# Five key blocks of 118 turned by the DMA, and value products of 256 columns, in a gated cross-attention layer

### What does this kernel compute?

```python
xn = layernorm(ctx, gamma_media, beta_media)        # 77 rows
ln = layernorm(layernorm(x), gamma_lat, beta_lat)   # 512 rows
q = ln @ Wq + bq
kv = concatenate([xn, ln], axis=1) @ Wkv + bkv      # 589 keys
k, v = split(kv, 2, axis=-1)
...
sim = einsum('bhid,bhjd->bhij', q * DH ** -0.5, k)
attn = softmax(sim, axis=-1)
out = einsum('bhij,bhjd->bhid', attn, v)            # then @ Wo + bo, tanh gate, residual
x = x + tanh(g_ffn) * ffn(layernorm(x))             # 9 SwiGLU branches, top 2 of 8 routed
```

### What was edited?

The 589 keys are laid out in five blocks of 118 (the last of 117) where they were four of 128 and one of 77. Each block of halves stays 128 wide; its last 10 columns are zeroed once. The DMA turns all five blocks of both halves. The transposes of the context on TensorE, the copy on ScalarE and their buffers go. The value products take two query tiles at a time, 256 columns.

```diff
+KB = 118
+PADDED = KT * KB
+ABREAST = 2
-        pt = sb("pt", [P, 2, 2 * QT, SEQ], F16)
-        pt_c = sb("pt_c", [CTX, 2, 2, SEQ], F16)
-        ident_h = sb("ident_h", [P, P], F16)
+        pt = sb("pt", [P, 2, 2 * KT, SEQ], F16)
...
-                    sp.wait_ge(weighed, (u - 1) * QT + t + 1)
+                    sp.wait_ge(weighed, (u - 1) * (QT // ABREAST) + t // ABREAST + 1)
...
-                                       halves[:, p, t, 0:QT, :, :].rearrange("q k a c -> q (k a c)")).then_inc(landed[p][t], 16)
+                                       halves[:, p, t, :, :, :].rearrange("q k a c -> q (k a c)")).then_inc(landed[p][t], 16)
...
-            pool.tensor_copy(ident_h[:, :], ident[:, :]).then_inc(consts, 1)
+            pool.memset(halves[:, :, :, :, :, KB:].rearrange("q p t k a c -> q (p t k a) c"), 0.0).then_inc(consts, 1)
...
-                    pool.wait_ge(ctx_turned, u - 1)
-                pool.tensor_scalar(halves[:, p, t, :, 0, :], probs[:, p, t, :, :], scaled[...], 1.0,
+                pool.tensor_scalar(halves[:, p, t, :, 0, 0:KB], probs[:, p, t, :, :], scaled[...], 1.0,
...
-            def keep_context(u, p):
-
-                act.wait_ge(ctx_turned, u + 1)
-                act.wait_ge(weighed, u * QT)
-                act.activation(pt_c[:, p, :, :].rearrange("k a q -> k (a q)"), ps_t[0][0:CTX, :].bitcast(F16),
-                               ACT.Copy).then_inc(ctx_kept, 1)
...
-                dve.scalar_tensor_tensor(halves[:, p, t, :, 1, :], probs[:, p, t, :, :], scaled[...],
-                                         halves[:, p, t, :, 0, :], ALU.mult, ALU.subtract).then_inc(lo_done, 1)
+                dve.scalar_tensor_tensor(halves[:, p, t, :, 1, 0:KB], probs[:, p, t, :, :], scaled[...],
+                                         halves[:, p, t, :, 0, 0:KB], ALU.mult, ALU.subtract).then_inc(lo_done, 1)
...
-            def turn_context(u, p):
-                ...
             def weigh(u, p, t):
...
-                for k in range(QT) if t < QT else [QT]:
+                for i in range(ABREAST):
+                    pe.wait_ge(landed[p][t + i], pair_of(u) * 16 + 16)
+                q = slice(t * P, (t + ABREAST) * P)
+                for k in range(KT):
+                    v_at, dst_at, n = at + k * INNER, to, min(KB, KEYS - k * KB)
...
+                    last = split_product(ps_o[:, bass.ds(dst_at, ABREAST * P)], (v_hi[0:n, v], v_lo[0:n, v]),
+                                         (pt[0:n, p, 2 * k, q], pt[0:n, p, 2 * k + 1, q]), start=False, stop=False)
+                last.then_inc(weighed, 1)
...
                         scores(u + 2, t, t % 2, True)
...
-                    last = weigh(u, p, t)
-                    if t < QT - 1:
-                        last.then_inc(weighed, 1)
-                    if t == 0:
-                        turn_context(u, p)
+                    if t % ABREAST == ABREAST - 1:
+                        weigh(u, p, t + 1 - ABREAST)
...
-                weigh(u, p, QT).then_inc(weighed, 1)
```

More of the change, by code:

```diff
@@ L24 @@
 KT = QT + 1
-PADDED = KT * P
+KB = 118
+PADDED = KT * KB
+ABREAST = 2
 HI_POOL, HI_ACT = (0, 1, 2), [3]
@@ L200, in flamingo_layer @@
         hi_pool, hi_act, lo_done = sem("hi_pool"), sem("hi_act"), sem("lo_done")
-        ctx_turned, ctx_kept = sem("ctx_turned"), sem("ctx_kept")
         landed = [[sem(f"landed{p}{t}") for t in range(QT)] for p in range(2)]
@@ L297, in high @@
                     pool.wait_ge(landed[p][t], u // 2 * 16)
-                    pool.wait_ge(ctx_turned, u - 1)
-                pool.tensor_scalar(halves[:, p, t, :, 0, :], probs[:, p, t, :, :], scaled[:, p * QT + t:p * QT + t + 1], 1.0,
+                pool.tensor_scalar(halves[:, p, t, :, 0, 0:KB], probs[:, p, t, :, :], scaled[:, p * QT + t:p * QT + t + 1], 1.0,
                                    ALU.mult, ALU.mult).then_inc(hi_pool, 1)
@@ L442, in high @@
                     act.wait_ge(landed[p][t], pair_of(u) * 16)
-                    act.wait_ge(ctx_turned, u - 1)
-                act.activation(halves[:, p, t, :, 0, :], probs[:, p, t, :, :], ACT.Copy,
+                act.activation(halves[:, p, t, :, 0, 0:KB], probs[:, p, t, :, :], ACT.Copy,
                                scale=scaled[:, p * QT + t:p * QT + t + 1]).then_inc(hi_act, 1)
-            def keep_context(u, p):
-                act.wait_ge(ctx_turned, u + 1)
-                act.wait_ge(weighed, u * QT)
-                act.activation(pt_c[:, p, :, :].rearrange("k a q -> k (a q)"), ps_t[0][0:CTX, :].bitcast(F16),
-                               ACT.Copy).then_inc(ctx_kept, 1)
             def weights_high(c):
@@ L482, in turn @@
                     exponentials(u + 2, 0, p)
-                keep_context(u, p)
                 if behind:
@@ L498, in _ @@
                         values_high(b * (2 * QT) + (QUERY_JOBS + s * PREP + c),
-                                    b * (KT * INNER) + ((s * PREP + c) // 2 * INNER + c % 2 * SEQ), P, c)
+                                    b * (KT * INNER) + ((s * PREP + c) // 2 * INNER + c % 2 * SEQ), KB, c)
                         if (s, c) in ((0, 2), (1, 2)):
@@ L503, in _ @@
                 at = (n // 2 * KT + QT) * INNER + n % 2 * SEQ
-                values_high(QUERY_JOBS + TOKEN_JOBS + n, at, CTX, n)
+                values_high(QUERY_JOBS + TOKEN_JOBS + n, at, KEYS - QT * KB, n)
             for t in range(QT):
@@ L546, in _ @@
             hidden_high(0, 0, 1)
-            keep_context(UNITS - 1, 1)
             output(1)
@@ L679, in low @@
                 dve.wait_ge(done, u * len(order) + order.index(t) + 1)
-                dve.scalar_tensor_tensor(halves[:, p, t, :, 1, :], probs[:, p, t, :, :], scaled[:, p * QT + t:p * QT + t + 1],
-                                         halves[:, p, t, :, 0, :], ALU.mult, ALU.subtract).then_inc(lo_done, 1)
+                dve.scalar_tensor_tensor(halves[:, p, t, :, 1, 0:KB], probs[:, p, t, :, :], scaled[:, p * QT + t:p * QT + t + 1],
+                                         halves[:, p, t, :, 0, 0:KB], ALU.mult, ALU.subtract).then_inc(lo_done, 1)
             def weights_low(c):
@@ L719, in _ @@
                         values_low(b * (2 * QT) + (QUERY_JOBS + s * PREP + c),
-                                   b * (KT * INNER) + ((s * PREP + c) // 2 * INNER + c % 2 * SEQ), P, c)
+                                   b * (KT * INNER) + ((s * PREP + c) // 2 * INNER + c % 2 * SEQ), KB, c)
             for n in range(MEDIA_JOBS):
                 at = (n // 2 * KT + QT) * INNER + n % 2 * SEQ
-                values_low(QUERY_JOBS + TOKEN_JOBS + n, at, CTX, n)
+                values_low(QUERY_JOBS + TOKEN_JOBS + n, at, KEYS - QT * KB, n)
             row_recip(0, 0)
@@ L911, in split_product @@
                 return pe.matmul(dst, w[1], x[0], start=False, stop=stop)
-            pe.sem_inc(weighed, QT)
+            pe.sem_inc(weighed, QT // ABREAST)
             pe.wait_ge(zeros_ready, 1)
@@ L1016, in weigh @@
-            def weigh(u, p, t):
[L1018 to L1023, removed]
-                for k in range(QT) if t < QT else [QT]:
-                    v_at, dst_at = at + k * INNER, to
+            def weigh(u, p, t):
+                at, to = u * P + seq_of(u, HEADS) * (KT * INNER - INNER), seq_of(u, HEADS) * SEQ + t * P
+                for i in range(ABREAST):
[3 more added lines that the diff above has]
+                    v_at, dst_at, n = at + k * INNER, to, min(KB, KEYS - k * KB)
@@ L1026, in weigh @@
                     if not isinstance(u, int):
                         v_at, dst_at = (pe.snap(a, min_val=0, max_val=top) for a, top in
-                                        ((v_at, V_COLS - P), (dst_at, BATCH * SEQ - (P if t < QT else SEQ))))
+                                        ((v_at, V_COLS - P), (dst_at, BATCH * SEQ - ABREAST * P)))
                     v = bass.ds(v_at, P)
[L1031 to L1037, removed]
@@ L1038, in weigh @@
-                return last
+                    last = split_product(ps_o[:, bass.ds(dst_at, ABREAST * P)], (v_hi[0:n, v], v_lo[0:n, v]),
+                                         (pt[0:n, p, 2 * k, q], pt[0:n, p, 2 * k + 1, q]), start=False, stop=False)
+                last.then_inc(weighed, 1)
             def turn(u, p, ahead=True, between=None):
@@ L1063, in _ @@
                     for c in range(PREP):
-                        values(b * (2 * QT) + (QUERY_JOBS + s * PREP + c), b * KEYS + (s * PREP + c) // 2 * P, P, c % 2, c)
+                        values(b * (2 * QT) + (QUERY_JOBS + s * PREP + c), b * KEYS + (s * PREP + c) // 2 * KB, KB, c % 2, c)
             for n in range(MEDIA_JOBS):
-                values(QUERY_JOBS + TOKEN_JOBS + n, n // 2 * KEYS + SEQ, CTX, n % 2, n)
+                values(QUERY_JOBS + TOKEN_JOBS + n, n // 2 * KEYS + QT * KB, KEYS - QT * KB, n % 2, n)
             for t in range(QT):
@@ L1112, in _ @@
             turn(UNITS - 8, 0)
-            turn(UNITS - 7, 1, between=lambda n: back(0) if n == 1 else None)
```

(5 more changed lines are left out.)

### Where does the old version spend its time?

How to read it: one execution, slowest core, us unless ns; L and a number is a source line. 1 busy time by engine, 2 the same in 40 slices (tenths; PEclk the granted TensorE clock), 3 DMA queues, 4 the chain that set the end, 5 groups by cost and what they waited for, 6 DMA issues and landing times.

```text
span 246.3 us, 6603 instructions
## 1 busy us (share of the span) xinstructions
PE 231.8 (94%) x2212; PEld 152.9 (62%) x2212; DVE 216.9 (88%) x504; ACT 162.5 (66%) x305; POOL 93.3 (38%) x120
## 2 busy tenths in 40 slices
PE   7999999999999999999989899879999999999992
PEld 2845344656777677767757577637757566656562
DVE  2589999999999999999999988982989998878786
ACT  2489799476977777887847776554675655665651
POOL 6500000430444432344429433098665931131310
PEclk9799999999999999999999999999999999999998
DMA  6980000075566676666595559743000000100001
GB/s 225 422 368 3 1 1 0 3 170 128 130 141 145 139 170 140 141 145 134 132 170 128 132 114 144 159 100 85 4 0 3 0 0 0 45 0 0 0 1 43
DMA packets 71546, 23.81 MB, mean 97 GB/s; under 512 B 67758, under 2 KB 71015, under 8 KB 71399
## 3 DMA queue, kind: packets, MB, share of 16 engines
q1 hardware_dynamic: 71328, 23.47, 39.2%
q10 hardware_dynamic: 199, 0.09, 0.1%
HBM read 6.26 MB, written 0.52 MB: 28 GB/s over the span
## 4 chain that ended last, share of the span: by engine, by line
DVE 47%; PE 24%; issue 18%; ACT 6%; POOL 2%; DVEq 2%; ACTq 0%; POOLq 0%
DVE halves L680 15%; DVE w_att L665 11%; DVE x_tok L846 6%; DVE v_lo L823 5%; ACT g_hi L535 4%; PE ps_s L909 3%; PE ps_s L911 2%; PE ps_s L910 2%; PE ps_t L916 2%; POOL halves L299 2%; DVE w_s L688 2%; PE ps_o L909 2%; PE ps_t L909 2%; PE ps_t L911 2%; PE ps_t L910 2%
## 5 line engine op out<-in xcount | busy, mean ns | idle before, releaser
L299 POOL TENSOR_SCALAR halves<-w_att,scaled 128x640 f16<-128x640 f32 x48 | 45.0, 954 | 101.2 <-DVE scaled L674 101.2
L437 ACT ACTIVATE w_att<-w_att,shift 128x589 f32<-128x589 f32 (+1 forms) x64 | 49.9, 781 | 31.4 <-DVE w_att L665 31.3
L680 DVE SCALAR_TENSOR_TENSOR halves<-w_att,scaled,halves 128x640 f16<-128x640 f32 x64 | 58.6, 936 | 1.2 <-POOL halves L299 1.2
L665 DVE TENSOR_SCALAR_CACHE_REDUCE w_att<-ps_s 128x589 f32<-128x589 f32 (+1 forms) x64 | 48.3, 765 | 2.7 <-PE ps_s L911 2.7
L909 PE MATMUL ps_o<-pt,v_hi 128*128 128x128 f16 x256 | 47.6, 220 | 3.0 <-DMA pt<-halves 3.0
L910 PE MATMUL ps_o<-pt,v_hi 128*128 128x128 f16 x256 | 47.3, 219 | 0.0
L911 PE MATMUL ps_o<-pt,v_lo 128*128 128x128 f16 x256 | 47.3, 219 | 0.0
L909 PE MATMUL ps_s<-kv_hi,g_hi 128*128 (+2 forms) x128 | 37.0, 290 | 0.8 <-DVE w_att L665 0.8
L910 PE MATMUL ps_s<-kv_lo,g_hi 128*128 (+2 forms) x128 | 36.9, 289 | 0.0
L530 ACT ACTIVATE v_hi<-ps_s 128x512 f32<-128x512 f32 x36 | 21.5, 598 | 21.9 <-PE ps_s L911 21.8
L911 PE MATMUL ps_s<-kv_hi,g_lo 128*128 (+2 forms) x128 | 31.1, 289 | 0.0
(11 more groups left out here) (168 smaller groups left out, 492.3 us busy)
## 6 DMA issues: line engine op xcount, KB each, us to landing
w_s<-in_w_ffn SPq DMA_DIRECT2D x1, 3456.0 KB, 15.5
pt<-halves SPq DMA_TRANSPOSE x64, 2.8
x_tok<-in_x SPq DMA_DIRECT2D x2, 256.0 KB, 5.1
w_att<-in_wk_t SPq DMA_DIRECT2D x1, 512.0 KB, 5.0
w_att<-in_wq_t SPq DMA_DIRECT2D x1, 512.0 KB, 5.9
w_att<-in_wv_t SPq DMA_DIRECT2D x1, 512.0 KB, 7.0
pt<-in_L_xattn_Wo SPq DMA_DIRECT2D x1, 512.0 KB, 7.9
out<-x_tok SPq DMA_DIRECT2D x1, 256.0 KB, 2.3
```

Source lines behind the costliest of these rows:

```text
L299: pool.tensor_scalar(halves[:, p, t, :, 0, :], probs[:, p, t, :, :], scaled[:, p * QT + t:p * QT + t + 1], 1.0, ALU.mult, ALU.mult).then_i ...
L437: act.activation(e, e, ACT.Exp, scale=-1.0, bias=shift[:, c], accum_out=denom[:, c]).then_inc(exp_done, 1)
L665: dve.tensor_scalar(w_att[:, bass.ds((p * QT + t) * PADDED, KEYS)], ps_s[bank][:, 0:KEYS], -EXP_SCALE, None, ALU.mult, ALU.min, accum_out= ...
L680: dve.scalar_tensor_tensor(halves[:, p, t, :, 1, :], probs[:, p, t, :, :], scaled[:, p * QT + t:p * QT + t + 1], halves[:, p, t, :, 0, :], ...
```

### How long did it take before?

| what | before |
|---|---|
| time, median of 3 runs | 248.37 us (248.37 to 248.52) |
| the profiled execution's own time | 248.11 us |
| its span | 246.3 us |
| busy PE / VectorE / ScalarE / GpSimd | 231.8 / 216.9 / 162.5 / 93.3 us |
| granted TensorE clock, mean | 0.99 |
| VectorE busy from 100 to 115 us | 14.93 of 15.00 us |
| mean busy share of the 16 DMA engines, 100 to 115 us | 0.67 |

### What did the forecast say?

VectorE was taken to bound the attention stage. Savings of 2.8 us (low halves), 1.5 us (late stalls) and 1 us (end), 5.3 us together, less 1.5 us for the pair's wait, net 3.8 us: 244.6 us, between 241.5 and 248.2.

### Faster or slower?

New time over old: 1.055, so slower.

The kernel after takes 262.15 us (median of 4 runs, 260.97 to 263.39) against 248.37 us before: a ratio of 1.055, 95% interval 1.050 to 1.061. It is 5.5% slower where 244.6 us had been forecast. The profiled execution took 262.56 us, its span is 260.7 us.

The account below looks back on a forecast made before the run.

Parts of the forecast that it names:

- VectorE is the limit, at 7.28 us a head, and a low half of 590 columns saves 0.05 us: Attention stage: VectorE busy with hardly a gap; shorter low halves save 0.2 us a head, 2.8 us over 14 heads.
- Ten blocks would land in about 3.5 us where eight took 2.8: DMA transposes of each tile: a quarter more blocks, landing from 2.8 to about 3.5 us, issuing 1.23 to 1.5 us.
- I charge 0.1 us a head: First product waits for two tiles; third tile's scores ready at 2.8 us, wanted at about 2.5; 1.5 us charged in all.
- 1.5 us from the stalls of the late heads: Late attention heads: 1.5 us counted as saved from VectorE's stalls when the context transposes ahead of the next scores go.
- 1 us from the end of attention: End of attention: the copy and the product of the context leave the chain, saving 1 us.
- The way to the other side: Landing about 4 us: each head waits 0.5 us for third tile's scores, 14 heads cost 4 us, 251 us; slower 0.09.

### Why was the prediction wrong?

The forecast was 244.6 us; the kernel took 262.15 us. The main cause is a closed loop through the DMA and TensorE, 8.07 us long, that took over from VectorE's own 7.28 us as what sets the length of a head. It runs from the low half of tile 1 through its landing, the products of tiles 0 and 1 and the scores of tile 2 to VectorE's copy of them, behind which the next head's low half of tile 1 stands. Two things made it that long, and they cost about the same: the products of two tiles in one piece, and turned blocks that had moved off a multiple of 256 bytes. With 64 unused bytes ahead of the halves, which put halves and turned copy back on such a multiple, the kernel took 255.3 us, with the pairing undone 254.4 us, and with both 248.2 us, which is the time before. Undoing both takes away the whole loss of 13.8 us.

- **VectorE is the limit, at 7.28 us a head, and a low half of 590 columns saves 0.05 us.** Right for the kernel before, and right for the saving: two low halves went from 1.68 to 1.57 us. VectorE's work fell to about 7.08 us a head (8.07 less the 0.99 us that it waits), but that was no longer the limit. With both causes undone the heads took 7.04 to 7.48 us.
- **Ten blocks would land in about 3.5 us where eight took 2.8.** The measured value, by luck. The forecast scaled the whole landing by a quarter. On multiples of 256 bytes ten blocks land in 3.1 us; the other 0.4 us came from the address. With eight blocks at the shifted address landing was 3.2 us, against 2.8 in the kernel before. That the smaller probabilities buffer moves all that lies behind it was not looked at.
- **"I charge 0.1 us a head" for the wait of the pair.** This is the step that failed. The forecast let low half 1 land 0.4 us into the head, put 1.6 us of products and 0.8 us of scores behind it, and came to 2.8 us where VectorE wants the scores at 2.5: 0.3 us late by its own terms, of which it charged 0.1 without a reason. Measured, the low half landed at 0.51 us, TensorE then waited 0.46 us before its first product, a term that the forecast had at nothing, the products took 1.65 and the scores with VectorE's start 0.96: 3.58 us, where VectorE was ready at 2.59. That is 0.99 us in each head, ten times the charge. The loop says the same: 0.76 low half, 3.45 landing, 0.46 wait, 1.65 products, 0.96 scores and start and 0.78 copy are 8.07 us, 0.99 more than VectorE's 7.08. With the forecast's own terms it comes to about 7.4 us, so the path was the right one and what it lacked was the wait and the full size of the others.
- **1.5 us from the stalls of the late heads.** Missed: VectorE still waited there for scores, 1.87, 1.69, 1.31, 1.20, 0.84 and 0.61 us among the longest. In TensorE's program these scores now stand behind the pair's products instead of the context's transposes; the waits were not followed one by one.
- **1 us from the end of attention.** Missed with the sign turned: from the last low half to the first hidden layer behind attention it took 9.86 us instead of 7.45. The last transpose was issued only 2.8 us after that low half, since the one before it was still being issued; it landed 3.60 us later, and 1.65 us of products followed.
- **The way to the other side** named this loop's effect, 0.5 us a head if landing grew to 4 us, and 251 us. The direction was right, the condition was not: 3.5 us was enough for twice that wait. By the forecast's own 0.3 us at 3.5, a landing of 4 us would have made 0.8 us and not 0.5. The chance of 0.09 for slower was far too low.

That the DMA's throughput was the limit was the strongest rival, with a busy share of 0.88 from 60 to 120 us. It falls twice. With the products of tiles 0 and 1 moved behind the third tile's scores, at the same load, the kernel took 253.4 us (the faster two of its four runs 250.3 and 251.6), with heads of 7.68 us; and with the 64 bytes added to that the share fell from 0.97 to 0.80 and the head stayed at 7.68 us. That head is another loop with the same 1.65 us of products in it, between the scores of tiles 2 and 3.

Not settled: what the fifth block costs by itself in the kernel after. Turned but unused in the kernel before it cost 5.8 us (254.1 us). In the kernel after, with the pairing undone and the 64 bytes put in, its cost and what the change saves came out even. The 64 bytes move the halves, their turned copy and all buffers behind them, so the runs do not tell whether the read or the write of a packet is the slower one.

### What carries over to other kernels?

Where a wait is put into one engine's program, follow what it releases around to where it starts again, add up the loop with every gap in it, also those between a landing and the first instruction behind it, and compare it with the busiest engine's work. Here a lateness of 0.3 us on paper was 0.99 us. Work that needs a late arrival belongs in small pieces behind work that does not need it: a product of 256 columns has the same columns as two of 128, but holds up what stands behind it for longer (1.65 us for 15 of them here, 0.84 to 1.2 us for 15 of 128). When a buffer changes its size, look at the addresses of all that lies behind it, above all of what the DMA reads and writes in pieces of 256 bytes.

### What did the hardware show unexpectedly?

- Buffers that start 192 bytes beyond a multiple of 256 made the DMA's turned packets of 256 bytes slower: 23.2 ns in the mean against 19.9 with the buffers 64 bytes further on, and a landing of 3.5 against 3.1 us. It cost this kernel 6.9 us. Only one packet in four was slower, so the median of 18 ns did not show it.
- In the heads run in a loop 0.46 us passed from landing to the first product of 256 columns, in the unrolled heads 0.14 us. Working out the addresses ahead of the wait left it at 0.46 us. With products of 128 columns it was 0.36 us.
- In the heads run in a loop the first tile's products of 128 columns were slow, and a wait ahead of them is not the reason: in the kernel before 12 of them took 1.08 us (103.03 to 104.11) with no idle time ahead, where 12 took 0.67 us in the other tiles and in the first unrolled head (110.47 to 111.14). With the pairing undone 15 took 1.19 to 1.26 us in most looped heads and 0.85 us behind a wait in unrolled ones. With 256 columns 15 products took 1.65 us in either.
